# K steps in another order, wider rounding, and the K weight on ScalarE's queue

## The diff under test

The K weight's four loads go from SP's queue to ACT's, and its squares come first on ACT and DVE. ACT runs `k_high` at the head of a step, and DVE runs `k_low` ahead of `add_k`. The addition of epsilon to the variance goes from POOL to DVE, and three of the low halves of xn from POOL to DVE. `quantise` rounds two blocks in one operation of 1,024 columns, and UP and ROUND give the blocks to other steps. The first `take_gram` is cut in two. PE runs products of 128 columns around its first transposes (`keep_warm`), and the sum of K's squares ahead of them.

```diff
-ROUND_K = [0] * 4 + [1] * 8 + [0] * 4
-ROUND_POST = [5]
-ROUND_GU = [2, 2, 2] + [1] * 9
-ROUND_Q = [1] * KC
+ROUND_K = [0] * 4 + [2, 0, 2, 0, 2, 0, 0, 0, 0, 0, 0, 2]
+ROUND_POST = [4]
+ROUND_GU = [2, 2, 2, 2, 0, 2, 2, 0, 2, 0, 0, 2]
+ROUND_Q = [0, 2, 0, 2]
-UP_K = [0] * 3 + [1] * 8 + [0] * 4 + [1]
-UP_POST = [2, 1, 1, 2]
-UP_GU = [2, 2] + [1] * 10
+UP_K = [0] * 2 + [1] * 8 + [0] * 5 + [1]
+UP_POST = [2, 2, 1, 1]
+UP_GU = [2, 2, 1, 1, 2, 1, 1, 1, 0, 1, 0, 1]
-            return t >= TPC and t % 2 == 1
+            return t >= TPC and t % 4 == 1
...
-            load_x(0)
-            load_x(1)
-            for k in range(KC):
-                sp.dma_start(raw[:, 0, k, :], raw_source(("k", 0))[:, k, :]).then_inc(k_landed[k], 16)
-            load_x(2)
-            load_x(3)
+            for t in range(TPC):
+                load_x(t)
...
 # POOL, rsqrt_var and rotate_k
-                n = done(pool.tensor_scalar(veps[:, t:t + 1], mv[:, t, 1:2], LN_EPS, 1.0, ALU.add, ALU.mult))
-                pool.wait_ge(pool_done, n)
...
-                pool.tensor_tensor(k[:, 1, :], rot[:, 0, 1, :], rot[:, 1, 0, :], ALU.add).then_inc(k_rotated, 1)
                 pool.wait_ge(pool_done, m)
                 pool.tensor_scalar(krn[:, t:t + 1], krn[:, t:t + 1], 1e12, KHAT_UP, ALU.min, ALU.mult)\
                     .then_inc(krn_ready, 1)
+                pool.tensor_tensor(k[:, 1, :], rot[:, 0, 1, :], rot[:, 1, 0, :], ALU.add).then_inc(k_rotated, 1)
...
 # ACT
-            xn_high(0)
+            for k in range(KC):
+                act.dma_start(raw[:, 0, k, :], raw_source(("k", 0))[:, k, :]).then_inc(k_landed[k], 16)
             sum_squares("k", 0)
             sum_squares("k", 1)
+            xn_high(0)
             xn_high(1)
             evacuate_turned(0)
             weight_high("k")
+            xn_high(2)
             evacuate_turned(1)
-            xn_high(2)
             for t in range(NT):
+                if t:
+                    k_high(t - 1)
                 if t + LAG < NT:
                     xn_high(t + LAG)
                 square_k(t)
                 if t + 2 < NT:
                     evacuate_turned(t + 2)
-                if t:
-                    k_high(t - 1)
                 scale_up(blocks_of(UP, t))
...
 # DVE, statistics
-                dve.bn_aggr(mv[:, t, :], bn6[:, t % 2, :]).then_inc(stats_ready, 1)
+                then(dve.bn_aggr(mv[:, t, :], bn6[:, t % 2, :]))
+                dve.tensor_scalar(veps[:, t:t + 1], mv[:, t, 1:2], LN_EPS, None, ALU.add).then_inc(stats_ready, 1)
...
 # DVE, quantise
-                for pair in range(blocks.start, blocks.stop, 2):
...
+                n = blocks.start
+                while n < blocks.stop:
+                    width = 2 if n % 2 == 0 and n + 1 < blocks.stop else 1
+                    key, k, end = QUANT[n // KC], n % KC, n + width
+                    big = magic[:, n % NMAGIC:n % NMAGIC + width, :]
+                    added = msum[:, n % 2:n % 2 + width, :]
...
+                    then(dve.scalar_tensor_tensor(added, big, MAGIC_MIN, raw_of(key)[:, k:k + width, :], ALU.max,
+                                                  ALU.add))
...
+                    dve.scalar_tensor_tensor(quantised(key, k, width), big, MAGIC_MIN, added, ALU.max, ALU.subtract)\
+                        .then_inc(rounded, width)
+                    n = end
...
 # DVE, before and in the K steps
             statistics(0)
+            k_square(2)
             normalise(0)
             statistics(1)
-            xn_low(0)
-            k_square(2)
-            normalise(1)
             squared = k_square(3)
             dve.wait_ge(dve_done, squared)
             add_squares("k")
+            xn_low(0)
+            normalise(1)
+            piece_scale("k")
+            statistics(2)
+            weight_low("k", 0, 1)
             xn_low(1)
-            statistics(2)
-            piece_scale("k")
             normalise(2)
-            weight_low("k")
+            weight_low("k", 1, KC)
...
                 if t == TPB + LAG:
-                    take_gram(0)
+                    take_gram(0, 0, 2)
                 if t + TPC < NT:
                     statistics(t + TPC)
                 if t + LAG < NT:
                     normalise(t + LAG)
+                if t == TPB + LAG:
+                    take_gram(0, 2, KC)
                 take_k(t)
                 if t:
+                    k_low(t - 1)
                     add_k(t - 1)
                 if t + LAG < NT and not low_by_pool(t + LAG):
                     xn_low(t + LAG)
-                if t:
-                    k_low(t - 1)
                 quantise(blocks_of(ROUND, t))
...
 # PE
+            def keep_warm(count):
+
+                pe.wait_ge(ident_ready, 1)
+                for _ in range(count):
+                    pe.matmul(ring_b[0][:, 0:P], ident[:, :], ident[:, :], start=True, stop=True)
...
+            keep_warm(40)
+            sum_partitions("k")
+            keep_warm(8)
             transposes(0)
-            sum_partitions("k")
+            keep_warm(12)
             transposes(1)
+            keep_warm(12)
             for t in range(NT):
                 k_tile(t)
```

More of the change, by code:

```diff
@@ L50 @@
 LAG = 3
-ROUND_K = [0] * 4 + [1] * 8 + [0] * 4
-ROUND_POST = [5]
-ROUND_GU = [2, 2, 2] + [1] * 9
-ROUND_Q = [1] * KC
+ROUND_K = [0] * 4 + [2, 0, 2, 0, 2, 0, 0, 0, 0, 0, 0, 2]
+ROUND_POST = [4]
+ROUND_GU = [2, 2, 2, 2, 0, 2, 2, 0, 2, 0, 0, 2]
+ROUND_Q = [0, 2, 0, 2]
 ROUND_END = [4]
 ROUND = ROUND_K + ROUND_POST + ROUND_GU + ROUND_Q + ROUND_END
-UP_K = [0] * 3 + [1] * 8 + [0] * 4 + [1]
-UP_POST = [2, 1, 1, 2]
-UP_GU = [2, 2] + [1] * 10
+UP_K = [0] * 2 + [1] * 8 + [0] * 5 + [1]
+UP_POST = [2, 2, 1, 1]
+UP_GU = [2, 2, 1, 1, 2, 1, 1, 1, 0, 1, 0, 1]
 UP_Q = [1] * KC
-UP_END = [3]
+UP_END = [4]
 UP = UP_K + UP_POST + UP_GU + UP_Q + UP_END
@@ L662, in _ @@
                     sum_squares("q", t - 5)
-                if t in (11, 12):
-                    weight_high("q", 2 * (t - 11), 2 * (t - 10))
+                if 11 <= t < 11 + KC:
+                    weight_high("q", t - 11, t - 10)
             k_high(NT - 1)
@@ L753, in piece_scale @@
                 root_power(r)
-                then(dve.tensor_scalar(scl[:, c:c + 1], r[:, 0:1], ROOT_OFFSET, 2.0 ** 15, ALU.mult, ALU.mult))
-                dve.reciprocal(inv[:, c:c + 1], scl[:, c:c + 1]).then_inc(scale_ready, 1)
+                dve.tensor_scalar(scl[:, c:c + 1], r[:, 0:1], ROOT_OFFSET, 2.0 ** 15, ALU.mult, ALU.mult)\
+                    .then_inc(scale_ready, 1)
+                dve.wait_ge(scale_ready, SPLIT.index(kind) + 1)
+                then(dve.reciprocal(inv[:, c:c + 1], scl[:, c:c + 1]))
             def weight_low(kind, k0=0, k1=KC):
@@ L800, in ffn_scale, with quantised @@
                     .then_inc(ffn_scale_ready, 1)
-            def quantised(key, k):
+            def quantised(key, k, width):
                 kind, n = key
                 if kind == "d":
-                    return wd[:, n * KC + k, :]
-                return (wg if kind == "g" else wu)[:, k, n * D:(n + 1) * D]
+                    return wd[:, n * KC + k:n * KC + k + width, :]
+                return (wg if kind == "g" else wu)[:, k:k + width, n * D:(n + 1) * D]
             def quantise(blocks):
-                for pair in range(blocks.start, blocks.stop, 2):
[L811 to L827, removed]
@@ new lines, in quantise @@
+                n = blocks.start
[4 more added lines that the diff above has]
+                    added = msum[:, n % 2:n % 2 + width, :]
+                    wait_raw(dve, key, k)
+                    dve.wait_ge(scaled_up, end)
+                    if n:
+                        dve.wait_ge(rounded, n)
+                    then(dve.scalar_tensor_tensor(added, big, MAGIC_MIN, raw_of(key)[:, k:k + width, :], ALU.max,
+                                                  ALU.add))
+                    if key[0] in "gu":
+                        dve.wait_ge(squares_ready, end)
+                    dve.scalar_tensor_tensor(quantised(key, k, width), big, MAGIC_MIN, added, ALU.max, ALU.subtract)\
+                        .then_inc(rounded, width)
+                    n = end
@@ L852, in k_low, with take_gram @@
                                          k_hl[:, t % NKH, 0, :], ALU.mult, ALU.subtract).then_inc(k_lo_ready, 1)
-            def take_gram(b):
-                if b == 0:
+            def take_gram(b, m0, m1):
+                if b == 0 and m0 == 0:
                     dve.wait_ge(wv_landed, 16)
-                for m in range(KC):
+                for m in range(m0, m1):
                     dve.wait_ge(gram_full, KC * ((b + 1) * TPB - 1) + m + 1)
@@ L1007, in _ @@
                     xn_low(t + LAG)
-                if t:
-                    k_low(t - 1)
                 quantise(blocks_of(ROUND, t))
-                if t == 4:
+                if t == 5:
                     row_scales()
@@ L1014, in _ @@
                     add_squares("q")
```

(21 more changed lines are left out.)

## What the kernel has to compute

```python
def _L0_attn_ref(X, W_in, b_in, W_out, b_out):
    QKV = jnp.einsum('bsd,ed->bse', X, W_in) + b_in
    Q, K, V = jnp.split(QKV, 3, axis=-1)
    Q, K = rope(Q, D // 2), rope(K, D // 2)
    A = jnp.sum(feature_map(K) * V, axis=-2)          # feature_map: x / max(norm, 1e-12)
    Y = A[:, None, :] * Q
    return jnp.einsum('bsd,ed->bse', Y, W_out) + b_out + X

def _quantized_matmul(x, w, scale):
    wq = w.astype(jnp.float8_e4m3fn).astype(x.dtype)
    return jnp.einsum('bsi,io->bso', x, wq) * scale

# _L0_ffn_ref: quantized(silu(quantized(x, gate)) * quantized(x, up), down), I = 1536
xn = _layernorm(x, axis=-1)
s = _L0_attn_ref(xn, ...)
g = _silu(_L0_ffn_ref(xn, ...))
x = x + s * g
```

## Where the time went without the edit

| | |
|---|---|
| time, median of 3 runs | 468.47 us (466.18 to 468.94) |
| the profiled execution | 467.03 us, its span 465.2 us |
| PE busy | 433.8 us (93%) |
| DVE busy | 257.8 us (55%) |
| ACT busy | 205.3 us (44%) |
| POOL busy | 176.1 us (38%) |

### Its profile

One profiled execution on the slowest core, in us unless ns is written; L12 is line 12 of the kernel. 1 busy time (PEld: TensorE's weight loads), 2 busy tenths in 40 slices (PEclk: granted clock), 3 DMA queues, 4 the chain that ended last, 5 costly groups with the idle time before them and its releaser, 6 DMA issues.

```text
span 465.2 us, 5797 instructions
## 1 busy us (share of the span) xinstructions
PE 433.8 (93%) x2070; PEld 199.7 (43%) x2078; DVE 257.8 (55%) x435; ACT 205.3 (44%) x386; POOL 176.1 (38%) x206
## 2 busy tenths in 40 slices
PE   2879888699998999999999999999999999999995
PEld 1334334244454444444444444444444444444442
DVE  5887788877789797946345401343640134355116
ACT  4655765553677755944235341014435111353410
POOL 2598898777553333706200072120006413000400
PEclk9989999799999999999999999999999999999999
DMA  7952017022022222021400000140000005000002
GB/s 249 332 203 55 24 50 243 2 92 90 1 92 91 92 91 84 8 90 53 130 1 0 0 1 0 35 147 1 0 2 0 0 1 182 1 0 0 1 0 90
DMA packets 15436, 29.48 MB, mean 63 GB/s; under 512 B 1712, under 2 KB 1712, under 8 KB 15408
## 3 DMA queue, kind: packets, MB, share of 16 engines
q1 hardware_dynamic: 15408, 29.12, 19.1%
HBM read 24.92 MB, written 4.19 MB: 63 GB/s over the span
## 4 chain that ended last, share of the span: by engine, by line
PE 79%; DVE 8%; ACT 6%; issue 4%; POOL 2%; DMA 1%; SPq 0%; DVEq 0%; ACTq 0%; POOLq 0%
PE ring_b L1117 32%; PE ring_a L1117 29%; PE ring_b L1187 8%; PE ring_b L1186 8%; DVE msum L818 2%; DVE work L834 1%; DMA raw<-w_qk_t 1%; DVE bn L705 1%; ACT fu L578 1%; ACT yy L547 1%; ACT xt_lo L528 1%; ACT xt_hi L527 1%; DVE wg L826 1%; DVE wu L826 1%; ACT wd L563 1%
## 5 line engine op out<-in xcount | busy, mean ns | idle before, releaser
L610 ACT ACTIVATE work<-ring_a,ngs 128x512 f32<-128x512 f32 x48 | 33.0, 687 | 112.5 <-PE ring_a L1117 112.5
L1117 PE MATMUL ring_b<-xt_hi,wu 128*128 128x512 f16 x192 | 72.8, 379 | 0.6 <-DVE wu L826 0.6
L1187 PE MATMUL ring_b<-wd,fu 128*128 128x512 bf16 x192 | 72.8, 379 | 0.4
L1117 PE MATMUL ring_b<-xt_lo,wu 128*128 128x512 f16 x192 | 72.8, 379 | 0.0
L1117 PE MATMUL ring_a<-xt_lo,wg 128*128 128x512 f16 x192 | 72.8, 379 | 0.0
L1117 PE MATMUL ring_a<-xt_hi,wg 128*128 128x512 f16 x192 | 72.8, 379 | 0.0
L1186 PE MATMUL ring_b<-wd,fu 128*128 128x512 bf16 x184 | 69.7, 379 | 0.9 <-ACT wd L563 0.9
L923 DVE TENSOR_TENSOR fu<-work,fu 128x512 f16<-128x512 f32 x36 | 24.9, 692 | 63.8 <-ACT fu L616 63.8
L1117 PE MATMUL ring_b<-fu 128*128 128x512 f16 x192 | 48.1, 404 | 3.4 <-DVE ring_b L860 3.4
L958 DVE TENSOR_TENSOR raw<-ring_b,ds_row 128x512 f32<-128x512 f32 x16 | 10.9, 690 | 70.3 <-PE ring_b L1187 70.2
L466 POOL TENSOR_TENSOR qtmp<-x_in,cosf 128x512 f32<-128x512 f32 x4 | 5.6, 1390 | 97.1 <-ACT x_in L589 97.1
(11 more groups left out here) (132 smaller groups left out, 778.5 us busy)
## 6 DMA issues: line engine op xcount, KB each, us to landing
x_in<-x SPq DMA_DIRECT2D x16, 256.0 KB, 3.2
raw<-x SPq DMA_DIRECT2D x16, 256.0 KB, 2.7
out<-yy SPq DMA_DIRECT2D x16, 256.0 KB, 2.1
raw<-gate_w SPq DMA_DIRECT2D x3, 1024.0 KB, 5.2
raw<-up_w SPq DMA_DIRECT2D x3, 1024.0 KB, 5.3
raw<-down_w SPq DMA_DIRECT2D x3, 1024.0 KB, 5.2
raw<-w_qk_t SPq DMA_DIRECT2D x4, 256.0 KB, 5.2
raw<-w_qk_t SPq DMA_DIRECT2D x1, 1024.0 KB, 6.1
```

The source lines that it names most:

```text
L610: nc.scalar.activation(silu_g[:, n % 2, :], ring_a[a % NA][:, :], ACT.Silu, scale=ngs[:, i:i + 1])\
L1117: last = pe.matmul(dst, lhs, rhs, start=start and n == 0, stop=stop and n == len(terms) - 1)
L1187: last = pe.matmul(dst[:, :], fu_lo[:, i, c:c + P], wd[:, i, :], start=False, stop=(i == IB - 1))
```

## Measured

Slower: a run takes 1.1% more time than it did.

The changed kernel took 472.96 us (median of four runs, 472.89 to 473.92), the kernel before 467.96 us in the same comparison: a ratio of 1.0111 with a 95% interval of 1.0087 to 1.0136. The change made it 1.1% slower, by 5.0 us. The profiled execution took 472.92 us, its span is 471.1 us. Single executions of the kernel before spread from 466.18 to 468.94 us, and the profiled one (467.03 us) lies 0.9 us under the median, so the two profiles differ by 5.9 us where the medians differ by 5.0.

The account below looks back on a forecast made before the run. It took TensorE as the bound, held up in the K steps by VectorE; 9.5 us from K steps and 0.5 us from the start made 10 us off 468.5, so 458.5 us, range 452 to 466.

Parts of the forecast that it names:

- 9.5 from shorter K steps: K steps: 14.0 us lost by TensorE from 30 to 95 us, less 4.5 us given back, leaves 9.5 us gained.
- 0.5 from the start: First K tile: short products before it may bring 4.64 us to 2.59, but more work precedes it; 0.5 us counted.
- Its first sentence: Past the K steps TensorE is nearly always busy, so what it loses in those steps reaches the end.
- TensorE's lost time: K steps, 30 to 95 us: 3.6 and 10.4 us lost, 14.0 in all, as waits and lowered clock, coming from VectorE.
- 0.5 us a step: K steps: given back for VectorE's own work, already at TensorE's pace and gaining epsilon and three subtractions; 4.5 us in all.
- the forecast's own measure: Warm K step on TensorE: twenty-four matmuls and eight transposes, 32 instructions, need 5.63 us; slower progress counts as lost time.
- The step that failed here: K steps: VectorE's 12.8 us and TensorE's 3.4 us of waits should mostly go, and the fall of the clock with them.
- The way to the slow side: VectorE's added work and 1,024-column operations delay each K tile, steps 0.5 us longer, eleven times: 474 us; slower had chance 0.08.

Follow-up runs that it names:

- the repairs: The changed kernel with the last quarter of q's low half made in step 14 and the start put back: 464.37 us, ratio 0.9925 to the kernel before.

## Review

### Why the prediction was wrong

It forecast 10 us less: 9.5 from shorter K steps and 0.5 from the start. Measured were 5.0 us more, 472.96 us against 467.96. The parts, as the runs show them, close: 3.5 us less for the K steps alone, 2.6 us more for the start, 5.9 us more for a wait behind the K steps. Of the 15.0 us between forecast and result, 6.0 are K steps that gave less, 3.1 the start and 5.9 the wait.

**The main cause of the slower kernel is that wait, and the prediction had no term for it.** Its first sentence took TensorE to be nearly always busy past the K steps, so that everything won there would reach the end. It asked what the change does to each K step, and never what the first product behind them needs. That product needs all of the q weight's low half. The change moved its last quarter to the last K step, on VectorE behind a rounding of two blocks of feed-forward weights (115.04 to 118.02 us, 3.0 us), and TensorE stood still from 114.76 to 119.02 us. When it went on, its clock was at the lower level for most of the next twelve matmuls, which took 4.27 us in place of 2.75. With only that quarter made one step earlier the kernel took 467.03 us in place of 472.96 us, and TensorE had no wait there.

**The start was forecast 0.5 us faster and is 2.6 us slower.** The forecast counted that short products may bring the first K tile from 4.64 to 2.59 us, and kept 0.5 us of that gain, since the tile now stands behind two transposes and more work. The tile took 4.44 us, and what stands before it cost 3.84 us and not the 1.5 us so allowed for. The short products repay nothing that shows in the time: with the weight's quarter made earlier, the kernel took 466.85 us without them and with TensorE's old order, 467.03 us with them, both 0.9986 of the kernel before. The first K tile starts at 17.69 us in the changed kernel, 13.85 before; with the whole start put back the kernel took 470.38 us in place of 472.96 us. From the trace, VectorE waits 2.56 us for a block of the K weight before it normalises anything, ScalarE splits the weight 2.2 us later, and a transpose ahead of the K tile waits for VectorE. Which of the moved loads and of the moves on VectorE and ScalarE costs most was not tried apart.

**The K steps went the way that was forecast, with 3.5 us in place of 9.5.** The forecast took TensorE's lost time, 14.0 us from 30 to 95 us, to follow from VectorE's wait for ScalarE's high half and from the emptying of the Gram banks, and gave back 0.5 us a step for VectorE's own work. Those waits did fall: with start and q weight repaired VectorE's is 4.0 us in place of 12.8, and TensorE's for the Gram banks 2.3 in place of 3.4. By the forecast's own measure, 5.63 us for 32 instructions, that kernel still loses an estimated 9.6 us of the 65 (315 instructions), so 4.4 came back there.

The step that failed here is that VectorE's wait, once gone, becomes TensorE's time. TensorE's largest wait in the K steps before the change, 7.3 us for ScalarE to empty its transposes, was not in the forecast; with the repairs that wait is gone, and one of 7.3 us for VectorE's low halves stands in its place. VectorE's freed time was filled: it was busy for 52.0 of the 65 us before and for 59.3 of them with the repairs, and steps 4 to 8 took 6.9 us each (7.3 before), 1.3 us over TensorE's 5.63. So the 0.5 us a step was the term put too low: 9.6 us over an estimated 9.8 steps (315 instructions, 32 a step) are 1.0 us each. Beside the epsilon and the subtractions that the forecast counted, the running sum of K, only moved behind the low half of K, went from a mean of 0.74 to 1.36 us. That this sum held the pace down is read from the trace; no run puts it back. With the three subtractions given back to GpSimd the time did not fall (467.43 in place of 467.03 us), and moving the roundings further apart did not help either (466.56 in place of 464.37 us): the work came up in front of the Gram banks.

**The way to the slow side** that the prediction named, K steps longer by 0.5 us each, gave 474 us, near the measured 472.96 us, but by luck: its reason did not occur, since the K steps are shorter.

### What to carry to other kernels

When a stage is reordered, list what the first work behind it waits for, and look where in the new order each of these is made; here one late operand cost 4.3 us of waiting and 1.5 us of slow clock. In the last steps of a stage, make what the next work needs at once first, and after it what is needed later, as the rounding was here. An engine that no longer waits for another does not pass its waits on one for one: VectorE's wait fell by 8.8 us, and the K steps got 3.5 us shorter. Fill the time that a reorder frees only up to the pace of the bound engine, here 5.63 us a step, and do not price an operation in its new place by its old duration.

### What the runs showed of the hardware

The same subtraction of 128x512 elements took VectorE 0.68 or 1.21 us. The timelines of DVE and POOL in the changed kernel:

```profile
67.91 0.68 DVE L714 TENSOR_TENSOR fu<-x_in,fu 128x512 f16<-128x512 f32 x1
...
72.44 1.21 DVE L714 TENSOR_TENSOR fu<-x_in,fu 128x512 f16<-128x512 f32 x1
```

```profile
67.40 1.00 POOL L440 TENSOR_TENSOR krn<-ksq,mhalf 128x1 f32<-128x1 f32 x1
...
71.94 1.17 POOL L438 TENSOR_TENSOR work<-work,table_or_y 128x256 f32<-128x256 f32 x1
```

The short one ran beside a power of one column on POOL, the long one beside a product of 256 columns. The Trainium skill, GPSIMD Engine Reference, section 1 (Specifications), says that GpSimd shares its SBUF interfaces with VectorE and that they contend where a VectorE instruction has two SBUF inputs; the subtraction has two, and these two rows agree with that. No run here takes POOL's product away to show it. The running sum of K, which has two such inputs as well, went from a mean of 0.74 us to 1.36 us (30 to 95 us) when its place in the step changed.

The short products at the start did not bring the first K tile to the faster pace of matmuls in the changed kernel. Forty of them took 4.45 us, 0.11 us apart, and ended at 5.97 us; TensorE then stood until the sum of squares at 10.99 us, and the next eight took 1.01 us, as slow a pace, although the profile has the granted clock at 1.00 for all of them. Twelve of them at 17.02 us took only 0.85 us. But the K tile right behind these ran with its matmuls 0.42 us apart from 18.09 us on, at a granted clock of 0.50:

```profile
17.70:21.00 3.30, 3.30 (x11) 1.18 (x9) 3.23 (x7) 0.90 (x2) 0.95 (x1) 0.50 0.38 82
```

In the kernel with the q weight's quarter made earlier, whose start is the same program, the tile took 3.34 us, so both paces followed the same products. The Trainium skill, TensorE: Matmul & The Clock Gate, Part 1, gives the array two clocks, 1.2 and 2.4 GHz; the 0.42 and 0.22 us between the query's matmuls, 512 columns each, agree with the two levels.
